# A feed-forward with experts: the weight rows made by VectorE and memory instead of TensorE, and part of the work one unit later

**Trace summary.** The page is one execution under the profiler, slowest core; times in us unless marked ns, Lnnn a source line. Parts: engine busy times, 40 slices in busy tenths (PEclk is TensorE's granted clock), DMA queues, the critical chain, the costliest instruction groups (busy, mean ns, idle before and its releaser), DMA issues.

```text
span 318.1 us, 6477 instructions
## 1 busy us (share of the span) xinstructions
PE 294.7 (93%) x2168; PEld 236.1 (74%) x2184; DVE 240.2 (76%) x725; ACT 147.4 (46%) x300; POOL 168.3 (53%) x250
## 2 busy tenths in 40 slices
PE   6899899699999999999989999999999999999990
PEld 3866566447667676677778888988889888888880
DVE  3599887968989999859666486694866849659676
ACT  3633275416675566668443434534345443253410
POOL 3970064916465464674362472725737266287823
PEclk9999999969999999999999999999999999999996
DMA  6766686013233030000514051050501406015102
GB/s 187 238 206 201 207 304 198 12 57 109 70 58 105 4 102 7 1 6 5 198 45 157 0 155 46 17 186 1 191 10 36 166 1 199 4 55 179 33 0 66
DMA packets 27541, 30.38 MB, mean 96 GB/s; under 512 B 3026, under 2 KB 18998, under 8 KB 27510
## 3 DMA queue, kind: packets, MB, share of 16 engines
q1 hardware_dynamic: 27012, 29.75, 29.5%
q10 hardware_dynamic: 498, 0.23, 0.3%
HBM read 22.27 MB, written 7.50 MB: 94 GB/s over the span
## 4 chain that ended last, share of the span: by engine, by line
PE 70%; DVE 16%; issue 8%; POOL 2%; ACT 1%; DMA 1%; ACTq 0%; POOLq 0%; DVEq 0%
PE banks L1367 24%; PE banks L1414 14%; PE banks L1297 7%; PE banks L1326 4%; DVE banks L890 4%; PE banks L1306 3%; PE banks L1310 2%; PE banks L1350 2%; PE banks L1330 2%; PE banks L1295 1%; PE banks L1266 1%; PE banks L1252 1%; POOL silu_w L631 1%; DVE m_split L899 1%; DMA w_in<-in_L_attn_Wq_dram 1%
## 5 line engine op out<-in xcount | busy, mean ns | idle before, releaser
L1367 PE MATMUL banks<-f_hi,up_gate 128*128 128x512 f32 x256 | 96.9, 418 | 0.5 <-ACT silu L790 0.5
L631 POOL TENSOR_TENSOR silu_w<-silu,wb_sb 128x512 f32<-128x512 f32 x48 | 62.4, 1314 | 22.2 <-ACT silu L790 15.7
L790 ACT ACTIVATE silu<-banks,gate_b 128x512 f32<-128x512 f32 x64 | 43.7, 684 | 46.6 <-PE banks L1367 36.7
L1086 DVE SCALAR_TENSOR_TENSOR hid_w<-banks,b_cols,silu_w 128x512 f32<-128x512 f32 x48 | 35.8, 747 | 35.2 <-POOL silu_w L631 30.8
L690 ACT ACTIVATE probs<-banks 128x1024 f32<-128x1024 f32 x64 | 48.4, 808 | 29.3 <-PE banks L1306 29.3
L1367 PEld LDWEIGHTS banks<-f_hi,up_gate 128*128 128x128 f32 x256 | 48.3, 188 | 10.6 <-DVE hid_w L1086 1.8
L890 DVE CUSTOM_DVE_ANT_0 banks<-banks,causal_keys 128x256 f32<-128x256 f32 x128 | 51.0, 451 | 5.2 <-PE banks L1297 5.1
L1414 PEld LDWEIGHTS banks<-down_w,hid_w 128*128 128x128 f32 x384 | 50.1, 191 | 3.9
L1414 PE MATMUL banks<-down_w,hid_w 128*128 128x128 f32 x384 | 50.6, 275 | 0.0
L1367 PE MATMUL banks<-f_lo,up_gate 128*128 128x512 f32 x128 | 50.1, 391 | 0.0
L560 POOL TENSOR_TENSOR step<-step 1x1 f32<-1x1 f32 x64 | 11.7, 183 | 63.0 <-ACT probs L690 63.0
(11 more groups left out here) (181 smaller groups left out, 503.0 us busy)
## 6 DMA issues: line engine op xcount, KB each, us to landing
wb_sb<-w_rows SPq DMA_DIRECT2D x48, 256.0 KB, 4.6
q_st<-qk_rows SPq DMA_DIRECT2D x8, 384.0 KB
k_st<-qk_rows SPq DMA_DIRECT2D x32, 96.0 KB
x_sb<-in_L_attn_x_dram SPq DMA_DIRECT2D x4, 256.0 KB, 4.2
qk_rows<-qk_parts SPq DMA_DIRECT2D x2, 512.0 KB, 3.1
qk_rows<-qk_parts SPq DMA_DIRECT2D x1, 1024.0 KB, 4.7
qk_rows<-xb_sb SPq DMA_DIRECT2D x1, 1024.0 KB, 4.7
qk_rows<-x SPq DMA_DIRECT2D x1, 1024.0 KB, 6.4
```

The lines of the kernel that those rows point to most:

```text
L631: pool.tensor_tensor(silu_w[e % 2][:], silu[e % 2][:], wb_sb[s % 2][:, e, :], ALU.mult).then_inc(silu_w_done, 1)
L790: act.activation(silu[u % 2][:], gate_bank[u % 2], ACT.Silu, bias=gate_b[:, e:e + 1]).then_inc(silu_done, 1)
L1086: dve.scalar_tensor_tensor(out=dst[:], in0=up_bank[u % 2], scalar=up_b, in1=factor[:], op0=ALU.add, op1=ALU.mult).then_inc(hid_done, 1)
L1367: last = pe.matmul(bank, w, f[s % NF][:], start=(k == 0), stop=(k == 2))
```

**Old kernel.**

- time, median of 3 runs: 319.92 us (319.03 to 320.43)
- the profiled execution's own time: 319.77 us
- its span: 318.1 us
- busy share of the span: TensorE, VectorE, GpSimd, ScalarE: 93%, 76%, 53%, 46%
- TensorE busy, 146 to 166 us: 18.2 of 20 us
- TensorE busy, 176 to 276 us: 100.0 of 100 us
- TensorE busy, 276 to 296 us: 19.5 of 20 us
- granted clock of TensorE, up to 307 us: 1.00

**Computes.**

```python
gate = xf @ router_W[j] + router_b[j]
_, ids = top_k(gate + gate_bias[j], 2)
sel = (ids[:, :, None] == arange(6)[None, None, :]).any(axis=1)
weights = softmax(where(sel, gate, -inf), axis=-1)         # 2 of 6 experts
h = einsum('nh,ehi->eni', xf, exp_Wup) + exp_bup[:, None, :]
h = silu(einsum('eni,eij->enj', h, exp_Wg) + exp_bg[:, None, :]) * h
eo = einsum('eni,eih->enh', h, exp_Wdown) + exp_bdown[:, None, :]
combined = einsum('ne,enh->nh', weights, eo)               # all 6 are computed
s = (xf @ share_Wup + share_bup).reshape(-1, 2, 128)       # two shared experts
s = silu(s @ share_Wg + share_bg) * s
y = xf + combined + (s @ share_Wdown + share_bdown).sum(axis=1)
xf = y * rsqrt(mean(y * y) + 1e-6) * norm_w[j]
```

**Patch.** weights_t goes, with ScalarE's two copies. VectorE transposes w_tok_s in blocks of 32x32, four DMAs write the blocks to memory in the order of rows, and a DMA reads the first 18 rows back as w_t. The down projections of the last two experts stand in units 1 and 2 of the next step instead of 0 and 1 (not in the last step), and what follows them moves one unit: the residual sum, mean square, rms, norm and end scale, and also the transposes, gates and routing of two steps ahead.

```diff
-RAW = 32
+RAW = 3 * E
+WCOLS = 32
@@ tiles
-        w_tok_s = sb("w_tok_s", [P, GT, RAW + E], F32R)
+        w_tok_s = sb("w_tok_s", [P, GT, WCOLS], F32R)
+        w_rows_s = [sb(f"w_rows_s{q}", [P, GT, WCOLS]) for q in range(2)]
-        w_raw = [sb(f"w_raw{q}", [RAW + E, GW]) for q in range(2)]
-        w_rows = nc.dram_tensor("w_rows", [2, E, GW], F32, kind="Internal").ap()
+        w_rows = nc.dram_tensor("w_rows", [2, RAW + E, GW], F32, kind="Internal").ap()
@@ SyncE
+        def experts_behind(s):
+            return {0: E - 2, 1: E - 1} if is_last(s) else {1: E - 2, 2: E - 1}
                 sp.wait_ge(wraw_copied, s + 1)
-                sp.dma_start(w_rows[q], w_raw[q][RAW:RAW + E, :]).then_inc(w_sent[q], 16)
+                for i in range(P // WCOLS):
+                    sp.dma_start(w_rows[q].rearrange("c (t i r) -> i c t r", t=GT, i=P // WCOLS)[i],
+                                 w_rows_s[q][WCOLS * i:WCOLS * i + RAW + E, :, :]).then_inc(w_sent[q], 16)
                 if s >= 2:
                     wait_from_1(sp, silu_w_done, E * (s - 1))
-                sp.wait_ge(w_sent[q], 16 * (s // 2 + 1))
+                sp.wait_ge(w_sent[q], 16 * (P // WCOLS) * (s // 2 + 1))
                 for e in range(E):
-                    sp.dma_start(wb_sb[q][:, e, :], w_rows[q, e].rearrange("(o t) -> o t", o=1).broadcast_to((P, GW))).then_inc(wb_in[q][e], 16)
+                    sp.dma_start(wb_sb[q][:, e, :], w_rows[q, RAW + e].rearrange("(o t) -> o t", o=1).broadcast_to((P, GW))).then_inc(wb_in[q][e], 16)
+                if s == 0:
+                    sp.wait_ge(wt_ready, 4)
+                if s >= 2:
+                    wait_from_1(sp, down_done, (E + 1) * (s - 2) + 1)
+                sp.dma_start(w_t[q][0:RAW, :].bitcast(F32), w_rows[q, 0:RAW, :]).then_inc(wt_in[q], 16)
@@ GpSimd
-                    if e == (3 if is_last(s) else 2) and s:
+                    if e == 3 and s:
                         rms(s - 1)
@@ ScalarE
-            def weights_t(s):
-                q = s % 2
-                act.wait_ge(wT_done, s + 1)
-                act.copy(w_t[q][0:3 * E, :], wT_bank[0:3 * E, :]).then_inc(wT_copied, 1)
-                if s >= 2:
-                    act.wait_ge(w_sent[q], 16 * (s // 2))
-                act.copy(w_raw[q][RAW:RAW + E, :], wT_bank[RAW:RAW + E, :]).then_inc(wraw_copied, 1)
...
-                    if u == 1 and s + 2 < len(steps):
+                    if u == 2 and s + 2 < len(steps):
                         high_part(s + 2)
-                    if u == 3 and s:
+                    if u == (3 if is_last(s) else 4) and s:
                         mean_square(s - 1)
-                    if u == 4 and s + 1 < len(steps):
-                        weights_t(s + 1)
@@ VectorE
-                wait(dve, wT_done, s)
+                wait(dve, wraw_copied, s)
...
+                dve.wait_ge(router_done, ROUTER_STEPS * (s + 1))
+                if s >= 2:
+                    dve.wait_ge(w_sent[s % 2], 16 * (P // WCOLS) * (s // 2))
+                dve.transpose(w_rows_s[s % 2][:].rearrange("p t c -> p (t c)"), w_tok_s[:].bitcast(F32).rearrange("p t c -> p (t c)")).then_inc(wraw_copied, 1)
...
-                if u == 2:
+                if u == 3:
                     add_residual(s, g, q, rnd)
                 if rnd < C - 1:
-                    if u == 6:
+                    if u == 7:
                         rms_norm(s, g, q)
                 else:
-                    if u == 3:
+                    if u == 4:
                         end_scale(s, q)
-                    if u == 6:
+                    if u == 7:
                         end_residual(s, g, q)
...
-                    if u == (2 if s == 0 else 1) and ahead:
+                    if u == 2 and ahead:
                         low_part(s + 2)
-                    if u in (4, 5) and ahead:
-                        route(s + 2, steps[s + 2][1], (0,) if u == 4 else (1, 2))
+                    if u in (5, 6) and ahead:
+                        route(s + 2, steps[s + 2][1], (0,) if u == 5 else (1, 2))
@@ TensorE
-                wait(pe, wraw_copied, s - 1)
-            def weights_t(s):
-                pe.wait_ge(router_done, ROUTER_STEPS * (s + 1))
-                wait_from_1(pe, flo_done, min(s + 2, len(steps)))
-                for t in range(GT):
-                    last = pe.transpose(wT_bank[:, P * t:P * t + P], w_tok_s[:, t, :].bitcast(F32), ident[:])
-                last.then_inc(wT_done, 1)
...
-                    if u < 2:
-                        if s:
-                            down_expert(s - 1, E - 2 + u)
-                    elif u == 2:
-                        wait_from_1(pe, wT_copied, s + 1)
+                    if s and u in experts_behind(s):
+                        down_expert(s - 1, experts_behind(s)[u])
+                    if u == 2:
+                        pe.wait_ge(wt_in[q], 16 * (s // 2 + 1))
...
-                    if u == (1 if s == 0 else 0) and s + 2 < len(steps):
+                    if u == 1 and s + 2 < len(steps):
                         transposes(s + 2)
-                    if u == 3:
-                        if s + 1 < len(steps):
-                            weights_t(s + 1)
+                    if u == 4:
                         if s + 2 < len(steps):
                             gates(s + 2)
```

More of the change, by code:

```diff
@@ L281, in program @@
         tanh_done = sem("tanh_done")
-        wT_done = sem("wT_done")
-        wT_copied = sem("wT_copied")
+        wt_in = [sem(f"wt_in{q}") for q in range(2)]
         gate_done = sem("gate_done")
@@ L323, in program @@
                   "dve": (res1_done, norm_done, x1_done, hid_done, xend_done, bn2_done, var2_done, ysum_done, flo_done),
-                  "act": (silu_done, wT_copied, ms_done),
+                  "act": (silu_done, ms_done),
                   "pool": (rstd1_done, silu_w_done)}
@@ L346, in program @@
         fT_bank, rout_bank = banks[:, 0, :], banks[:, 1, 0:GT * 2 * E]
-        wT_bank = banks[0:RAW + E, 0, :]
         gate_bank = [banks[:, 2, :], banks[:, 4, :]]
@@ L742, in batch @@
                 exps(4 * b + 3, 1)
-                if last:
-                    act.wait_ge(wt_ready, 4)
-                    weights_t(0)
                 if not last:
@@ L1174, in _ @@
                         layernorm(B - 1)
-                    if u in (4, 5) and ahead:
-                        route(s + 2, steps[s + 2][1], (0,) if u == 4 else (1, 2))
+                    if u in (5, 6) and ahead:
+                        route(s + 2, steps[s + 2][1], (0,) if u == 5 else (1, 2))
                     if s + 1 == len(steps):
-                        behind(s - 1, {1: 2, 2: 3, 5: 6}.get(u, 0))
+                        if u == 1:
+                            add_residual(s - 1, steps[s - 1][0], (s - 1) % 2, C - 1)
+                        if u == 2:
+                            end_scale(s - 1, (s - 1) % 2)
+                        if u == 5:
+                            end_residual(s - 1, steps[s - 1][0], (s - 1) % 2)
                         if u == 5:
@@ L1554, in _ @@
                         down(s, q, w_t[q], down_b_parts[:], True, False, range(TB if s + 1 == len(steps) else GT))
-                    elif is_last(s):
+                    elif is_last(s) and u > 2:
                         if u == 3:
@@ L1564, in _ @@
                         down(s, q, hid_sum, down_w[:, E, :], False, False).then_inc(down_done, 1)
-                    else:
+                    elif u > 3:
                         down_expert(s, u - 4)
-                    if u == (1 if s == 0 else 0) and s + 2 < len(steps):
+                    if u == 1 and s + 2 < len(steps):
                         transposes(s + 2)
-                    if u == 3:
-                        if s + 1 < len(steps):
-                            weights_t(s + 1)
+                    if u == 4:
                         if s + 2 < len(steps):
```

**Estimate beforehand.** TensorE, busy throughout the feed-forward stage, was taken to set the time. 319.9 - 3.1 - 0.5 + 0.3 + 1.2 = 317.8, with part of the bunching 317.9 us, range 315.2 to 320.8.

**After the run.** Change in run time: +0.93%.

The changed kernel takes 322.73 us (median of 9, 321.04 to 324.57) against 319.92 us (median of 9, 318.83 to 320.73); the ratio is 1.0093, 95% interval 1.006 to 1.0125. The change makes the kernel slower by about 3 us, though TensorE has 28 transposes less in this stage. The profiled execution, 321.04 us with a span of 319.3 us, is the fastest of the nine; the losses read from it are therefore smaller than those of the median.

A forecast was written before the change was run, and what follows sets the result against it.

The forecast's parts named there:

- the forecast gain of 2 us: Whole kernel: all terms together, from 319.9 us down to 317.9 us.
- The added DMAs: Way of the weights through memory: hidden within most of a step, except at worst about 1 us in the first.
- the lost wait: TensorE's wait for f_lo, 0.86 us at the second of eight weight transposes, expected to absorb the first step's DMA cost.
- Seven transposes gone from TensorE: Feed-forward stage: seven weight transposes leave TensorE's stream, 0.44 us each, about 3.1 us won.
- 0.2 us of stall at each of six boundaries: Step boundaries: ScalarE holds the next step's first silu behind the router's later tanh; 1.2 us lost in all.
- The rival with 1.4 us at each: Six boundaries: VectorE recovers nothing, 8.4 us lost, about 324.7 us; no own chance, slower by over 0.5% had 0.19.
- 0.5 us for end statistics bunched in the last unit of two steps: Last unit of two steps: end statistics bunch there and cost 0.5 us, only partly counted in the 317.9 us.
- 0.5 us won of the wait for f_lo: Second of the eight weight transposes: 0.5 us won of 0.86 us of waiting.
- The eighth transpose, in attention: Last attention batch, where exponentials and masks end last: removing this weight transpose was given no gain.
- VectorE's transpose: VectorE's transpose of 128x128 weights, replacing TensorE's: should take 0.2 to 0.3 us.
- a delay of the first step: Start of the first step: VectorE's 128x128 transpose delays it by 0.3 us, and no other step.

The follow-up runs named there:

- the rows alone: Changed kernel with all units back as before, weight rows still by VectorE and memory; 321.15 us, ratio 1.0062 to the kernel before.
- the later unit alone: Kernel before with the same calls moved one unit later, TensorE's transposes and ScalarE's two copies kept; 321.1 us, ratio 1.0020.

**Why the prediction was wrong.**

Forecast were 317.9 us (315.2 to 320.8) and faster by over 0.5%; measured were 322.73 us against 319.92 us. The main cause of the loss is a wait of TensorE in the first step: the product with the down biases needs w_t, and its DMA stands in SyncE's queue behind six broadcasts of 256 KB. With this DMA issued ahead of the broadcasts, and nothing else altered, the kernel took 320.12 us; the ratio to the kernel before fell from 1.0093 (1.006 to 1.0125) to 1.0021 (1.0001 to 1.0041). A second pair of kernels, both with VectorE's call end_residual one unit earlier, gave nearly the same: 1.0053 to 0.9971. So by the times this wait is worth 2.3 to 2.6 us, of some 3 us net; by the intervals each of the two values is uncertain by over 1 us, and neither reaches zero. The trace of the changed kernel, the fastest of its nine executions, shows less, 1.41 us idle and 1.58 us in the stage's length; another kernel with the same order of DMAs showed 2.27 us idle. Whether the other executions wait longer, or the rest is noise, was not seen.

Without this wait the kernel is no faster than before, so it explains the loss and not why the forecast gain of 2 us stayed away. That lies in the steady steps and in the last three.

Point by point:

- "The added DMAs have most of a step to land, except in the first, where at worst they cost about 1 us that the lost wait would have taken anyway." This step failed. The writes to memory are issued 2 us sooner than the old one (146.59 against 148.62), but four of them take 3.26 us to issue, the queue then waits 1.2 us for the last to land, the six broadcasts take 2.71 us to issue, and w_t lands 4.73 us after that: at 158.5 us, where TensorE needed it at 157.2. The cost was 2.3 to 2.6 us by the times and 1.6 us by the trace, not 1 us. It does not hide behind the lost wait for f_lo either. That wait was won by the later unit: with this unit and the old transposes, TensorE waited neither for w_t nor for f_lo, and step 0 to 1 took 19.44 instead of 20.57 us.
- Seven transposes gone from TensorE at 0.44 us each, 3.1 us. The size of one is right, but a steady step became only 0.23 us shorter (19.63 to 19.40). With the transposes gone and all units as before it became 0.03 us shorter: TensorE then waits for VectorE's hid_w. That TensorE's busy share of 100% makes it the sole limit was the error; VectorE's chain through the router had next to no slack behind it. The room comes back only when the down projections stand later as well: with them later, and the router in its old units, a steady step took 19.12 us, against 19.60 us with the rows alone.
- 0.2 us of stall at each of six boundaries, for the silu behind the later tanh. Right in mechanism, somewhat small: with the router put back to its old units and all else kept (w_t first in step 0, end_residual after unit 6), a steady step fell from 19.42 to 19.12 us, 0.30 us, and the wait for the silu was gone from the trace. The rival with 1.4 us at each did not come: the tanh came only 0.4 us later in its step instead of 2.3 us, so VectorE did recover most of its lateness. (By the prediction's own figures, 2.3 us later, 1.4 us sooner and 1.9 us spare, this rival would have cost 1.8 us at each boundary.)
- 0.5 us for end statistics bunched in the last unit of two steps, of which the sum took 0.1 us. Right in mechanism, much too small: the stretch from step 5's bias product to the end of the span grew by 2.4 us (61.59 to 63.99), though two transposes are gone from it. With end_residual alone put back, TensorE's longest wait there, 1.31 us for hid_w, fell to 0.17 us and the stretch to 63.20 us; in a kernel with w_t first as well the stretch was 63.20 us too, and putting the router back took another 1.1 us off (62.06). The remaining 0.5 us, and the 0.9 us of the two transposes, were not taken apart.
- 0.5 us won of the wait for f_lo: it was 0.86 us, all of it. The eighth transpose, in attention, gives nothing: right as far as it can be seen, since TensorE's next wait for o_norm is 1.03 instead of 0.58 us. VectorE's transpose took 0.31 us, just above the estimate (0.2 to 0.3); a delay of the first step by it was not told apart from the scatter. The Trainium skill, "VectorE: DVE Perf Modes", section "The three transpose paths", gives 311 ns for 128x128 in bf16 and says that only blocks of 32x32 are transposed; here float32 took the same 0.31 us, and the four DMAs exist because of the blocks.

With three corrections the idea pays: w_t first in step 0, end_residual after unit 6 and the router in its old units gave 317.3 us, ratio 0.9946 (0.9917 to 0.9975).

**What to carry to other kernels.**

A small transfer with an early consumer should go ahead of large ones in the same queue; ask this for the first pass of a pipeline by itself, since the slack of the steady passes is not there. Work taken off an engine that is busy all the time is worth at most what the next engine's chain allows: look for its waits of 0.2 us, and test by removing the work alone. When a group of calls is moved together, price each by the engine whose order it changes; here the down projections did better one unit later, the router and end_residual where they were.

**What the runs showed of the hardware.**

The two forms of the write to memory hold the same 12 KB, but the one made of many short runs took longer to issue: SyncE needed 0.77 us (median of 32) for each write of 24 partitions by four runs of 128 B, against 0.28 us for one of six rows of 2 KB. Though the writes began 2 us sooner, the first broadcast was issued 0.36 us later (151.04 against 150.68). Columns: engine, line, op, duration ns min/median/max; after, then before:

```profile
L507 SPq DMA_DIRECT2D w_rows<-w_rows_s x32: 757/766/827, 146.6 to 283.5; - x32
```

```profile
L503 SPq DMA_DIRECT2D w_rows<-w_raw x8: 278/278/289, 148.6 to 282.8; - x8
```

Executions of one kernel also differ in the mean granted clock of TensorE: of the later unit alone, three with 0.989 had spans of 316.7 to 316.9 us and four with 0.977 spans of 319.5 to 320.3 us. In every trace a stretch at the lower of the two levels (0.50) stands in the attention, around a wait of TensorE of 3.9 us for m_split that ends near 64 us. It is not equally long: from 63 to 69 us in the kernels before and after, from 65 to 67 us in the one with the later unit alone. All of it lies ahead of the feed-forward. One profiled execution can lie 2.5 us off its median (318.56 against 321.1 us); the ledger by stages, from a mark that both kernels have, doesn't suffer from this part of the scatter.
